# Products for the softmax maxima from the keys' high part alone, in pairs on the two row halves of TensorE

## The diff under test

For chunks 0 to 2 a unit on TensorE is now a pair: two products over 64 rows each, the first from row half 0 with group `2 * c`, the second from row half 1 with group `2 * c + 1`, each with the high part of the keys alone, and each into its own bank. Before the first of them TensorE waits until both banks are free. The number of products, their columns and the maxima on VectorE stay as they are; chunk 3 (66 columns, four products into one bank) is untouched. The list of slots places a pair where one or two units stood.

```diff
--- before.py
+++ after.py
@@ -493,21 +493,29 @@
         KEYS_AFTER = {4: 0, 8: 1}
 
 
-        AHEAD_UNITS = [("max", q, u) for q in range(2) for u in range(UNITS)] + ["diagA"]
-        SLOTS_OF = [[("max", 2, 0), ("max", 2, 1)],
-                    [None, None, ("max", 2, 2)],
-                    [("max", 2, 3), ("max", 2, 4), ("max", 2, 5)],
-                    [("max", 2, 6), ("max", 2, 7), ("max", 3, 0)],
+        PAIRED = (0, 1, 4, 5)
+
+        def names_in(slot):
+
+            if slot is None:
+                return []
+            return [slot, (slot[0], slot[1], slot[2] + 2)] if slot[0] in ("max", "next") and slot[1] < CQ - 1 else [slot]
+
+        AHEAD_UNITS = [name for q in range(2) for u in PAIRED for name in names_in(("max", q, u))] + ["diagA"]
+        SLOTS_OF = [[("max", 2, 0)],
+                    [None, None, ("max", 2, 1)],
+                    [("max", 2, 4)],
+                    [("max", 2, 5), None, ("max", 3, 0)],
                     [("max", 3, 4)],
                     [None, None, "diagB"],
-                    ["factor", ("next", 0, 0), ("next", 0, 1)],
-                    [("next", 0, 2), ("next", 0, 3), ("next", 0, 4)],
-                    [("next", 0, 5), ("next", 0, 6), ("next", 0, 7)],
-                    ["denA", ("next", 1, 0), ("next", 1, 1)],
-                    [("next", 1, 2), ("next", 1, 3)],
-                    [("next", 1, 4), ("next", 1, 5)],
-                    [("next", 1, 6), ("next", 1, 7)]]
-        BATCH_UNITS = [u for units in SLOTS_OF for u in units if u is not None] + ["diagA", "sums", "denB"]
+                    ["factor", ("next", 0, 0)],
+                    [("next", 0, 1), None, ("next", 0, 4)],
+                    [("next", 0, 5)],
+                    ["denA", ("next", 1, 0)],
+                    [("next", 1, 1)],
+                    [("next", 1, 4)],
+                    [("next", 1, 5)]]
+        BATCH_UNITS = [name for slots in SLOTS_OF for slot in slots for name in names_in(slot)] + ["diagA", "sums", "denB"]
         DIFF_AT = 5
         AHEAD, PER_BATCH = len(AHEAD_UNITS), len(BATCH_UNITS)
         assert PER_BATCH % 2 == 0
@@ -624,13 +632,22 @@
                 _, q, u = name
                 n = even(chunk_cols(q))
                 c = u // 4
-                pairs = [u] if q < CQ - 1 else range(u, u + 4)
                 if q == 0 and u == 0:
                     pe.wait_ge(s["qm_ready"], 1 + b + 1)
                 if u % 4 == 0:
                     pe.wait_ge(s["kz_ready"], 1 + 2 * CQ * b + 2 * q + c + 1)
+                if q < CQ - 1:
+                    both = names_in(name)
+                    bank_of_second = unit_bank(here, both[1])
+                    for half, bank in enumerate((bank_of(here, name), bank_of_second)):
+                        lines = slice(S * half, S * half + S)
+                        j = u % 4
+                        nc.tensor.matmul(bank[:, 0:n], q_max[lines, 2 * c + half, 2 * j:2 * j + 2, :].rearrange("p h q -> p (h q)"),
+                                         keys_parts[lines, 2 * c + half, 512 * q:512 * q + n], start=True, stop=True,
+                                         skip_group_check=True).then_inc(s["max_filled"], 1)
+                    return
                 bank = unit_bank(here, name)
-                for r, pair in enumerate(pairs):
+                for r, pair in enumerate(range(u, u + 4)):
                     g, j = pair // 2, pair % 2
                     mm = nc.tensor.matmul(bank[:, r * n:(r + 1) * n], q_max[:, g, 2 * j:2 * j + 2, :].rearrange("p h q -> p (h q)"),
                                           keys_parts[:, g, 512 * q:512 * q + n], start=(r == 0), stop=True, skip_group_check=True)
@@ -659,7 +676,7 @@
             keys(0, 0)
             for q in range(2):
                 keys(0, q + 1)
-                for u in range(UNITS):
+                for u in PAIRED:
                     scores_for_max(None, ("max", q, u), 0)
             keys(0, CQ - 1)
             values_keys1(0, 0)
@@ -1535,8 +1552,8 @@
 
             for q in range(2):
                 keys_low(0, q)
-                for u in range(UNITS):
-                    maximum(None, ("max", q, u))
+                for name in [name for u in PAIRED for name in names_in(("max", q, u))]:
+                    maximum(None, name)
             minus_maximum(0, 0, number(None, ("max", 1, UNITS - 1)))
             keys_low(0, 2)
             keys_low(0, 3)
@@ -1560,8 +1577,8 @@
                 den = rden[:].rearrange("p c k -> p (c k)")
                 outputs = onorm[:].rearrange("p c e q -> p (c e q)")
 
-                def units(names):
-                    for name in names:
+                def units(slots):
+                    for name in [name for slot in slots for name in names_in(slot)]:
                         if name == "diagB":
                             maxima_on_diagonal(b, "diagB", 1, 1 + 2 * CT * b)
                         elif name == "factor":
```

## What the kernel has to compute

```
Q = query @ Wq.T + bq
K = key_value @ Wk.T + bk
V = key_value @ Wv.T + bv
...
scores = jnp.einsum('bhsd,bhtd->bhst', Q, K) * scale
attn = jax.nn.softmax(scores, axis=-1)
ctx = jnp.einsum('bhst,bhtd->bhsd', attn, V)
```

## The kernel as it stood

| | |
|---|---|
| time, median of 3 runs | 2073.2 us (2067.8 to 2076.74) |
| the profiled execution | 2072.82 us, span 2071.1 us |
| mean granted TensorE clock | 0.927 |
| TensorE matmul busy | 1812.0 us (87%) |
| TensorE weight load busy | 1363.0 us (66%) |
| VectorE busy | 1339.9 us (65%) |
| ScalarE busy | 773.9 us (37%) |
| GpSimd busy | 801.5 us (39%) |
| products for the maxima (L635) | 528 instructions, 198.7 us busy |
| maxima on VectorE (L1492) | 400 instructions, 269.7 us busy, 685 ns each |

### Its profile

The page is one execution under the profiler, slowest core; times in us unless marked ns, Lnnn a source line. Parts: engine busy times, 40 slices in busy tenths (PEclk is TensorE's granted clock), DMA queues, the critical chain, the costliest instruction groups (busy, mean ns, idle before and its releaser), DMA issues.

```text
span 2071.1 us, 36874 instructions
## 1 busy us (share of the span) xinstructions
PE 1812.0 (87%) x12470; PEld 1363.0 (66%) x12470; DVE 1339.9 (65%) x2501; ACT 773.9 (37%) x1429; POOL 801.5 (39%) x559
## 2 busy tenths in 40 slices
PE   5999999999999999999999999667797779998582
PEld 3777777777777777777777777543544547776471
DVE  6776776776777777777777776658613665555504
ACT  3444544544544544544444454202210122221122
POOL 3435535545545545545544544216001000000574
PEclk9999999999999999999999999778899889999796
DMA  3221221221221221221221220330002000003296
GB/s 128 62 76 42 73 75 42 73 75 42 73 75 42 73 75 42 73 71 45 73 58 59 62 66 0 133 119 1 1 0 84 18 1 1 1 1 112 66 306 205
DMA packets 69194, 135.89 MB, mean 66 GB/s; under 512 B 14705, under 2 KB 30538, under 8 KB 68508
## 3 DMA queue, kind: packets, MB, share of 16 engines
q1 hardware_dynamic: 66076, 127.01, 20.8%
q0 software_dynamic: 3072, 8.26, 1.4%
HBM read 96.55 MB, written 12.58 MB: 53 GB/s over the span
## 4 chain that ended last, share of the span: by engine, by line
PE 68%; DVE 15%; issue 7%; ACT 3%; POOL 3%; DMA 2%; DVEq 0%; ACTq 0%; SPq 0%; POOLq 0%
PE psum L715 8%; PE psum L591 7%; PE psum L592 6%; PE psum L593 6%; PE psum L552 5%; PE psum L709 4%; PE psum L682 4%; PE psum L635 4%; PE psum L691 4%; PE psum L972 3%; DVE arena L1492 2%; PE psum L902 2%; DVE keys_parts L1532 2%; DVE arena L1503 2%; POOL arena L2076 2%
## 5 line engine op out<-in xcount | busy, mean ns | idle before, releaser
L2060 POOL TENSOR_TENSOR arena<-arena 128x1024 f32<-128x1024 f32 x144 | 349.4, 2426 | 136.6 <-ACT arena L1227 136.6
L1492 DVE TENSOR_REDUCE arena<-psum 128x1 f32<-128x512 f32 x400 | 269.7, 685 | 101.4 <-PE psum L635 96.9
L1214 ACT ACTIVATE arena<-arena 128x256 f32<-128x256 f32 (+1 forms) x209 | 87.3, 418 | 498.4 <-DVE arena L1550 498.4
L1227 ACT ACTIVATE arena<-psum 128x512 f32<-128x512 f32 (+1 forms) x416 | 224.9, 592 | 104.7 <-PE psum L691 96.9
L715 PE MATMUL psum<-arena 128*128 128x256 f32 (+1 forms) x832 | 235.2, 405 | 0.0
L635 PE MATMUL psum<-keys_parts,q_max 128*128 128x512 f32 (+1 forms) x528 | 198.7, 407 | 7.2 <-DVE arena L1492 6.8
L1532 DVE TENSOR_TENSOR keys_parts<-arena,keys_parts 64x512 fp32r<-64x512 f32 (+1 forms) x272 | 155.1, 570 | 67.5 <-ACT keys_parts L1177 63.5
L591 PE MATMUL psum<-w_hi,ctx_hi 128*128 128x512 f32 (+1 forms) x418 | 191.6, 458 | 3.0 <-ACT keys_parts L1177 3.0
L2049 POOL TENSOR_TENSOR arena<-arena 128x256 f32<-128x256 f32 (+1 forms) x176 | 129.6, 737 | 161.8 <-DVE arena L1555 160.2
L1975 POOL TENSOR_TENSOR rstd<-vareps,minus_half 128x8 f32<-128x8 f32 x6 | 9.9, 1648 | 454.1 <-DVE vareps L1409 454.1
L592 PE MATMUL psum<-w_lo,ctx_hi 128*128 128x512 f32 (+1 forms) x418 | 179.9, 430 | 0.0
(11 more groups left out here) (289 smaller groups left out, 3393.1 us busy)
## 6 DMA issues: line engine op xcount, KB each, us to landing
arena<-in_ctxT SPq DMA_DIRECT2D x48, 512.0 KB, 4.4
arena<-in_ctx SPq DMA_DIRECT2D x48, 512.0 KB, 4.2
keys_max<-keys_parts SPq DMA_DIRECT2D x96, 256.0 KB, 5.1
arena<-in_w_gu SPq DMA_DIRECT2D x16, 768.0 KB, 11.8
expert_rows<-after_loop SPq DMA_DIRECT2D x8, 768.0 KB, 9.9
arena<-in_w_dn SPq DMA_DIRECT2D x16, 384.0 KB, 10.5
arena<-expert_rows SPq DMA_DIRECT2D x8, 768.0 KB, 10.0
arena<-in_w_q SPq DMA_DIRECT2D x1, 2048.0 KB, 7.9
```

Of the source, the lines that this page charges most:

```text
L1227: nc.scalar.activation(PT[t % 2][0:n, c], sbank[0:n, c], ACT.Exp).then_inc(s["exp_done"], 1)
L1492: ins = nc.vector.tensor_reduce(maxq[:, u:u + 1, q], bank[:, 0:n], AX, ALU.max)
L2060: nc.gpsimd.tensor_tensor(accP[0:n], accP[0:n], PT[t % 2][0:n], ALU.add).then_inc(s["acc_done"], 1)
```

## Expected

TensorE was taken to set the pace. Each of 200 pairs would cost 0.24 + 0.18 = 0.42 us against 0.47, saving 10 us or a little more: 2062 us, between 2030 and 2105.

## Timing with the edit

Change in run time: +2.0%.

The changed kernel took 2116.05 us (median of four runs, 2115.2 to 2125.6) against 2072.69 us before it: 1.0205 times the time, with a 95% interval of 1.0166 to 1.0244, and 43.4 us more. So it is slower; whether by more than 2% is open, as the interval reaches to both sides of it. The profiled execution spans 2114.0 us, at a mean granted clock of 0.929.

What follows compares the result with a forecast made beforehand.

Steps and rivals of the forecast that it cites:

- TensorE sets the pace, so its time counts nearly one for one, and VectorE has room: From 600 to 912 us TensorE is busy 298.77 of 312 us, VectorE 228.78; TensorE time removed is saved nearly one for one.
- The halves of a pair stream side by side: In each of 200 pairs, two 512-column products stream in 0.24 us in place of 0.47; 46 us saved if shape changes were free.
- The rival that the prediction named, halves one after the other: Halves share weight path or output columns: a pair costs 0.47 + 0.18 = 0.65 us, 36 us more, 2109 us; slower: chance 0.28.
- Two changes of shape at 0.09 us each: Around most pairs, array shape changes in and out cost 0.18 us: 0.42 us per pair against 0.47, saving 10 us.
- Claiming both banks adds little wait, because pairs stand 4.7 us apart: Before each pair, waiting for both banks costs little: pairs are mostly about 4.7 us apart, two maxima take 1.4 us.

## Afterwards

### Why the prediction was wrong

The prediction was 2062 us, slightly faster, between 2030 and 2105 us; the kernel took 2116.05 us against 2072.69. The main cause is the claim on both banks: with the two pairs that stood directly behind another unit put one slot later, the kernel took 2091.48 us, and with the units ahead of the loop one by one again as well, 2085.07 us. So 31 of the 43 us hang on the claim (a pair starts only when both banks are free): TensorE waits for VectorE to empty a bank, and ahead of the loop also works at a lower granted clock (0.82 in place of 0.90 from 52 to 104 us) behind those waits. The rest is the row halves: with full 128-row products in the pairs of that last kernel it took 2070.54 us, so that changing the shape of the array cost 14.5 us more than the overlap saved. The two parts add up to 2 us more than the loss, as that kernel lies 2 us under the one before. The other order agrees: with the claim as in the change and full 128-row products the kernel took 2099.88 us, 29 us above these 2070.54 us.

- **TensorE sets the pace, so its time counts nearly one for one, and VectorE has room.** Right for TensorE's waits, too simple for its work. The waits at the two places came to 20.5 us in most of the loop, and moving the two pairs took 24.6 us off. But of 0.17 us more for each of 192 pairs in the loop, 33 us, only 14.5 us showed in the total. VectorE's room was an average: at single places TensorE did wait for it.
- **The halves of a pair stream side by side.** Right. Their records start 4 ns apart, and with both products on one half they start 0.34 us apart and the kernel takes 2150.13 us. By the Trainium skill, "TensorE: Matmul & The Clock Gate", section Measured speedup vs the span model, packed products take one product's duration and about 4 ns for each further tile; the 4 ns between the starts here agree. The rival that the prediction named, halves one after the other, was not what made the kernel slow; that its 2109 us lie close to the time is luck.
- **Two changes of shape at 0.09 us each.** Wrong in size, and by enough to turn its sign. The way in costs 0.10 us, near the 0.09 us of the prediction (the rows it went by, 0.32 us to the next start across a change less 0.24 without one, give 0.08). The way out was never read; it was taken to be the same. It costs 0.19 us until the next product starts and 0.12 us more in the products behind it, since their weights are loaded only once the pair is through. A pair stands for about 0.64 us and not 0.42, against 0.47 for two full products. The net, 14.5 us lost in place of 10 us saved, is softened by shorter waits of 7.8 us in most of the loop.
- **Claiming both banks adds little wait, because pairs stand 4.7 us apart.** Wrong, and this was the failed step that counts. The distance from pair to pair was judged, and not the distance from a pair to whatever used its two banks last. The transposed factors and the first denominators use the same two banks and stood directly ahead of a pair, with VectorE's part of them still to come: 0.9 and 0.6 us of wait in each batch. Ahead of the loop the pairs follow each other with nothing between, and each takes 1.9 to 2.1 us where two maxima need 1.4; single units one by one took that back (6.4 us).

### What to carry to other kernels

Before packing products into parts of the array, read what a change of shape costs in both directions, by the starts of the products ahead and behind and by whether their weight loads still run ahead; a burst has to save more than that, and here a single pair of 512 columns saves 0.23 us for 0.4 us. An instruction that claims all buffers of a ring turns a double buffer into a single one: look for the last user of each, of any kind, and put other work between. Slots are cheap to move, and that alone gave back more than half of this loss.

### What the runs showed of the hardware that was not expected

- Leaving the row halves costs more than entering them: 0.10 us in, 0.19 and 0.12 us out, at nearly every one of the twelve places of a batch. The last part is about half as long at one place, and where the quarters follow directly it does not show: there the quarters start 0.42 us after the pair and take their usual 0.58 us until the next work (starts at 752.67, 753.09 and 753.67 us in the changed kernel).
- Two products of 64 rows and 512 columns on the same row half hold the engine for 0.34 and 0.32 us (medians over the batches), where full products follow each other every 0.23 us. The 0.34 us are not special to the half. With the claim as in the change and all pairs over 128 rows, the two products of a pair also start 0.34 us apart at the two places where the pair has just waited for a bank, and the first full product behind a pair on the row halves leads the next by 0.34 us as well. So a product that starts after a stop of the engine sets the next one back by about 0.11 us, in either shape, and the last part of the price of leaving the row halves is of the same size.
